# ScalarE's first norm of a later batch, moved from an iteration's end to the middle of the next

## The diff under test

The application of the first norm leaves the end of iteration `i` (batch `i+3`) and is put into the middle of an iteration (batch `i+2`), behind the silu of the shared part and ahead of the copies that follow it. So the norm of a batch is applied in the iteration that transposes it. For batch 1 the place in ScalarE's list stays the same.

```diff
                     hi(ot[0], ps_qo, o_hi)
                 if inside(i - 2):
                     shared_silu(i - 2, 0)
+                if within(i + 2) and i > -2:
+                    ln1_apply(i + 2)
                 if i == BATCH:
                     tokens_hi(0, 0)
                 if inside(i - 2):
...
                 if within(i + 2):
                     queries_hi(i + 2, 1)
-                if within(i + 3):
-                    ln1_apply(i + 3)
```

## What the kernel has to compute

```python
x = x + xattn(layernorm(x), W_qkv, W_o, ..., ctx, ctx, 54)
x = x + ffn(layernorm(x), gate_w, w13, w2, sw13, sw2)

def xattn(x, ..., K_mem, V_mem, clip_k):
    Q = (x @ W_qkv.T)[..., :D]
    scores = coef * einsum('bsd,bnd->bsn', Q, K_mem)
    scores = scores - max(scores)
    thr = top_k(scores, clip_k)[0][..., -1:]
    att = softmax(where(scores < thr, -inf, scores))
    return einsum('bsn,bnd->bsd', att, V_mem) @ W_o.T

def ffn(x, ...):
    scores = softmax(x @ gate_w.T); topk_w, topk_ids = top_k(scores, 6)
    out = sum over experts e of combine[:, e] * swiglu(x, w13[e], w2[e])
    return out + swiglu(x, sw13, sw2)
```

## The kernel as it stood

| | us |
|---|---|
| median of 3 runs | 1206.38 (1205.79 to 1210.7) |
| profiled execution, its own time | 1203.98 |
| its span in the trace | 1202.2 |
| TensorE busy, whole span | 1119.6 (93%) |
| attention part, TensorE busy in 126 to 163 us | 34.06 of 37 |
| the same in 163 to 200 us | 34.08 of 37 |
| ScalarE busy in 163 to 200 us | 18.40 of 37 |
| VectorE busy in 163 to 200 us | 27.81 of 37 |

### Profiler output for the unedited kernel

One profiled execution on the slowest core, in us unless ns is written; L12 is line 12 of the kernel. 1 busy time (PEld: TensorE's weight loads), 2 busy tenths in 40 slices (PEclk: granted clock), 3 DMA queues, 4 the chain that ended last, 5 costly groups with the idle time before them and its releaser, 6 DMA issues.

```text
span 1202.2 us, 24627 instructions
## 1 busy us (share of the span) xinstructions
PE 1119.6 (93%) x6782; PEld 1042.7 (87%) x6783; DVE 562.2 (47%) x1442; ACT 320.9 (27%) x597; POOL 577.1 (48%) x368
## 2 busy tenths in 40 slices
PE   4679989977976999999999999999999999999998
PEld 4579988966966999999999999999999999999997
DVE  5668767785572434343434343434343434333332
ACT  4424545421421222222222222222222222122221
POOL 3542256456665454055044054143489888764400
PEclk9889998978987999999999999999999999999999
DMA  8345478684795442444242442442487977987821
GB/s 299 126 155 191 159 286 299 253 307 163 282 330 188 143 161 73 159 147 157 77 154 78 153 152 80 152 152 80 152 214 195 251 202 165 213 184 152 187 81 50
DMA packets 91208, 210.36 MB, mean 175 GB/s; under 512 B 10416, under 2 KB 10416, under 8 KB 88608
## 3 DMA queue, kind: packets, MB, share of 16 engines
q0 software_dynamic: 27024, 83.57, 25.2%
q1 hardware_dynamic: 48880, 98.51, 24.3%
q10 hardware_dynamic: 15264, 27.79, 6.3%
HBM read 113.76 MB, written 96.08 MB: 175 GB/s over the span
## 4 chain that ended last, share of the span: by engine, by line
PE 68%; POOL 2%; DMA 2%; issue 1%; DVE 0%; SPq 0%; ACT 0%; DVEq 0%; ACTq 0%; POOLq 0%
PE ps L761 39%; PE ps L784 21%; PE ps L749 5%; PE ps L771 3%; POOL sorted_dram L1683 2%; DMA sorted_dram<-xn_all,idx 1%; DMA acc<-y_dram,rows_y 0%; DMA y_dram<-arena 0%; DMA arena<-sorted_dram 0%; DVE tail L1164 0%; DVE acc L1466 0%; DVE arena L1472 0%; ACT tail L935 0%; SPq L546 0%; ACTq L1029 0%
## 5 line engine op out<-in xcount | busy, mean ns | idle before, releaser
L761 PE MATMUL ps<-slots,tail 128*128 (+1 forms) x3120 | 533.6, 326 | 0.0
L761 PEld LDWEIGHTS ps<-slots,tail 128*128 128x128 f32 x3120 | 499.5, 189 | 0.0
L784 PE MATMUL ps<-slots,tail 128*128 (+1 forms) x1170 | 290.5, 393 | 6.2 <-DVE tail L1164 6.2
L784 PEld LDWEIGHTS ps<-slots,tail 128*128 128x128 f32 x1170 | 216.8, 189 | 44.6 <-DVE tail L1164 6.8
L935 ACT ACTIVATE tail<-ps 128x512 fp32r<-128x512 f32 (+2 forms) x276 | 140.7, 558 | 301.2 <-PE ps L749 277.1
L1758 POOL CAST slots<-raw 128x4352 fp32r<-128x4352 f32 x16 | 62.9, 3934 | 307.6 <-PE ps L784 293.3
L1164 DVE TENSOR_TENSOR tail<-ps,tail 128x512 fp32r<-128x512 f32 (+2 forms) x276 | 165.7, 639 | 76.4 <-ACT tail L935 76.1
L1460 DVE SCALAR_TENSOR_TENSOR arena<-arena,weight,ps 128x352 f32<-128x352 f32 x106 | 61.5, 580 | 268.7 <-ACT arena L1025 268.7
L1802 POOL DMA_INDIRECT acc<-y_dram,rows_y x96 | 148.8, 1550 | 52.8 <-issue 30.6
L1025 ACT ACTIVATE arena<-ps 128x352 f32<-128x352 f32 x130 | 60.3, 464 | 412.2 <-PE ps L761 412.2
L1760 POOL TENSOR_TENSOR slots<-raw,slots 128x4352 fp32r<-128x4352 f32 x16 | 153.4, 9589 | 1.4
(11 more groups left out here) (169 smaller groups left out, 847.8 us busy)
## 6 DMA issues: line engine op xcount, KB each, us to landing
y_dram<-zeros SPq DMA_DIRECT2D x14, 2048.0 KB, 13.7
arena<-sorted_dram SPq DMA_DIRECT2D x106, 264.0 KB, 2.7
y_dram<-arena ACTq DMA_DIRECT2D x106, 256.0 KB
raw<-w POOLq DMA_DIRECT2D x14, 1408.0 KB
raw<-w POOLq DMA_DIRECT2D x28, 256.0 KB
arena<-xn_dram SPq DMA_DIRECT2D x24, 256.0 KB, 3.4
sorted_dram<-zeros SPq DMA_DIRECT2D x17, 264.0 KB, 3.1
acc<-x SPq DMA_DIRECT2D x8, 512.0 KB, 8.8
```

The source lines that it names most:

```text
L761: mm = pe.matmul(bank, a[:, c, :], slots[:, bass.ds(off + at, INNER)], start=c == 0 and part == 0 and w == 0, stop=c == KC - 1 and part == 1)
L784: mm = pe.matmul(ps_y[j % 2], a[:, c, :], slots[:, bass.ds(off + at, D)], start=c == 0 and part == 0 and w == 0, stop=c == HC - 1 and part ...
```

## Measured

The kernel now needs 1.3% less time.

The changed kernel took 1191.02 us (median of four executions, 1190.25 to 1193.99); the kernel before, run beside it, 1206.09 us (1205.77 to 1210.7). The ratio is 0.9871, with a 95% interval of 0.9842 to 0.99: 15 us, or 1.3%, faster. The profiled execution of the changed kernel took 1193.99 us, span 1192.2 us; TensorE was busy 1118.4 us of it, 94%.

The account below looks back on a forecast made before the run. The prediction took TensorE to be held before `attend` by the copy of the probabilities, and to be the bound after the attention part. Gains of 2.8 + 0.4 + 6.2 + 2.4 = 11.8 us gave 1195 us, range 1190 to 1202.

Parts of the forecast that it names:

- TensorE is held at the top of an iteration until the probabilities have been copied: Top of each iteration: `attend` starts only after ScalarE copies the probabilities and VectorE makes the low half; idle there is true wait.
- TensorE's five gaps in front of `attend` shrink by 1.4, 1.4, 0.4, 3.3 and 2.9 us: At the five boundaries carrying a norm, idle before `attend` shrinks: 2.8 us at the first two, 0.4, then 6.2 us.
- The clock gives back 2.4 us: Fifth `attend`: with its gap gone, its 24 matmuls take 3.13 us instead of 5.49, winning 2.4 us more.
- The new place, where ScalarE waits anyway, is free: Behind the silu, ScalarE idles 5.59 us until TensorE's next transpose; the norm is cheap there, its root some 10 us old.
- Iteration 0, where the norm now comes later, costs nothing: In iteration 0 the transpose comes about 1.4 us later, but VectorE's top-k rounds last longer, so nothing was counted.
- The gain is carried to the end: After the attention part TensorE is the bound and scatters start from the last batch's norm, so the gain should reach the end.

## Afterwards

### Why the prediction was right, and which term was too small

The main cause of the 15 us is that ScalarE, in program order, applied the first norm of a batch three ahead before it copied the probabilities that TensorE stood waiting for, and that at two of the five boundaries this norm itself waited for GpSimd's root, which stood behind six scatter instructions. With ScalarE's order left as it was and only the root put ahead of the scatters, the kernel took 1197.52 us against 1209.11 (ratio 0.9897; the whole change 0.9871; by the 1206.35 us of all 36 executions of the kernel before it is 8.8 us), and 9.3 of the 11.6 us that the change wins between the second and the sixth start of `attend` (the products of the probabilities, one in each iteration from 1 on) were won. So the wait for the root, and the slow matmuls behind it, are the larger part. That the norm costs without such a wait too is shown by moving only the norms of batches 2 to 5: the gaps at the first three boundaries shrank from 4.82, 2.42 and 0.37 us to 3.42, 1.21 and none.

- TensorE is held at the top of an iteration until the probabilities have been copied: right. TensorE's idle time in front of `attend` over the whole span fell from 16.8 to 7.7 us, and in iterations 2 to 5 TensorE is now busy without a break. The Trainium skill's page "PSUM — Partial Sum Buffer", section "Engine vs sequencer instructions", states that the queues of ScalarE, VectorE and GpSimd are strict FIFO; the trace agrees in both of the lists concerned: the copy started 1.4 us behind the norm's start where both stood side by side (88.16 and 89.57 us in the kernel before), and the root, at 159.71 us, behind the end of the sixth scatter, at 159.68 us.
- TensorE's five gaps in front of `attend` shrink by 1.4, 1.4, 0.4, 3.3 and 2.9 us: right. Measured 1.40, 1.22, 0.37, 3.27 and 2.88 us, 9.1 us together. With the norm of batches 6 and 7 alone in its new place the last two went and the others stayed; the kernel took 1195.58 us against 1209.11.
- The clock gives back 2.4 us: the mechanism held, and this is the term that was too small. I took it only for the fifth `attend`, whose 24 matmuls had taken 5.49 us against 3.13 for the fourth. Over the four of iterations 2 to 5 the matmuls took 16.17 us in one trace of the kernel before and 16.37 in another, and 12.20 us in both traces of the changed kernel: 4.0 to 4.2 us. Another 0.8 to 1.1 us of the 11.6 (by the two traces of the kernel before) lies in the work just behind them, 0.3 of it in the shared matmuls behind the fifth (4.34 against 4.01 us). I read one execution's slow stretch as that boundary's own; with a gap of the same length it can fall on another boundary. Nearly all of it fell behind the gaps of 2.4 to 3.3 us; behind the gap of 0.37 us the matmuls took 3.12 us in both traces.
- The new place, where ScalarE waits anyway, is free: right. With the norm written twice there, the kernel took 1.6 us more than the changed kernel beside it, not 9, and from the second to the sixth start of `attend` it was the same 134.41 us. The root was 6.7 us old when the norm of batch 6 used it, not the 10 us that I named; nothing hung on it.
- Iteration 0, where the norm now comes later, costs nothing: right. The transposes waited 1.10 us for the norm, and TensorE's next wait, for VectorE, fell from 6.26 to 4.94 us; from the start of the matmuls ahead of both waits to the start of those behind them it was 10.28 us before and 10.27 after.
- The gain is carried to the end, as TensorE is the bound behind the attention part and the scatters start from the last norm: right for the medians, only in part in the traces. From the attention part 1.4 + 1.2 + 11.6 = 14.2 us are to be had, and the medians differ by 15.1 and, in a second measurement, 13.9 us. The profiled executions differ by 10.0 us in the first pair of traces and by 10.4 in the second. At the start of the routed part TensorE is not the bound: it stands idle for the scattered tokens, 11.59 us before and 8.34 after in the first pair, 7.58 and 11.22 in the second. The eighth `attend`, some 85 us ahead, started 11.9 and 16.6 us earlier in the changed kernel, the matmuls of the first routed block 13.41 and 12.55, so what reaches the routed part goes by the scatters. The lead fell further, to 10.0 and 10.4 us, by the end; why stays open. The other 4 to 5 us of the medians' difference lie in executions without a trace: the two traced ones of the kernel before were 2.1 and 2.9 us quicker than its median, those of the changed kernel 3.0 and 1.0 us slower than its own.

The predicted 1195 us was 4 us above the measured 1191.02. The sum behind it was 11.8 us and the attention part gained 14.2: 1.6 us more from the clock (4.0 instead of 2.4), 1.1 us from the work behind it, and 0.3 us less from the gaps and their rounding. The rest is within what the differences of the medians of these two kernels vary by from one measurement to the next (15.1 and 13.9 us). That the sum comes so close to the medians is in part luck, as 14.2 us were won ahead of the routed part but only 10.0 and 10.4 us are left at the end of the traces.

### What to carry to other kernels

Look at what stands in front of the instruction that the bounding engine waits for, on every engine of the hand-over: work for a later batch there costs its own length, and whatever it waits for itself. Give such work a place where its engine waits anyway and its inputs are old, or move what it waits for; here moving two of the norms, or the root alone, brought 12 us of the 15 by the kernel before run beside them, and 9 to 11 by the median of all its 36 executions (1206.35 us). A gap of TensorE costs its length and can cost slow matmuls behind it; at the five boundaries that carried a norm, gaps of 2.4 us and more did in some executions, and gaps of 0.4 and 1.2 us in no trace. Count this second cost for every longer gap as a mean over several executions, not for the one gap at which a trace happens to show it.

### What the runs showed of the hardware

The same gap left TensorE fast or slow from one execution to the next. In front of the fourth `attend` of the kernel before it stood idle 3.27 us in one trace and 3.28 us in the other, after the same work; the 24 matmuls took 3.13 us in the first and 5.49 us in the second. Without a gap in front they take 3.02 us. The granted clock in the 5.5 us from the start of these matmuls was 1.00 in the first trace and 0.50 in the second, which are the two levels, 2.4 and 1.2 GHz (columns: stretch, its length, busy us of TensorE, its weight loads, VectorE, ScalarE and GpSimd with instructions, TensorE's granted clock, DMA share, GB/s):

```profile
163.50:169.00 5.50, 5.41 (x40) 5.41 (x41) 5.50 (x23) 4.92 (x8) 4.58 (x5) 1.00 1.05 410
...
162.10:167.60 5.50, 5.44 (x25) 5.44 (x26) 5.50 (x23) 3.28 (x6) 3.82 (x4) 0.50 1.05 413
```

The Trainium skill's page "TensorE: Matmul & The Clock Gate", section "What's actually happening", states that the clock depends on how busy TensorE has been of late, that the array has just these two levels, and that the same kernel shows different numbers of slow matmuls from run to run. The traces agree: 1.00 and 0.50 of full speed, and 3.13 and 5.49 us behind equal gaps.

The times of one kernel tend to go with this clock. Of ten executions of the kernel before, run together, the five with a mean granted clock of 0.969 or more took 1203.0 to 1205.2 us, the two at 0.966 took 1206.6, the three at 0.965 took 1209.2 to 1211.2. The changed kernel, with fewer gaps, stood at 0.970 to 0.973 beside them. In the 22 other executions of the kernel before that were run beside the experiments the tie is looser: those at 0.966 took 1205.5 to 1210.1 us. Which stretch of the long executions was slow, no trace here shows.
